# Reciprocals of the softmax turned in blocks of 32 before they are stored, and their broadcast asked for amid the next tile's transfers

**Trace summary.** One profiled execution on the slowest core, in us unless ns is written; L12 is line 12 of the kernel. 1 busy time (PEld: TensorE's weight loads), 2 busy tenths in 40 slices (PEclk: granted clock), 3 DMA queues, 4 the chain that ended last, 5 costly groups with the idle time before them and its releaser, 6 DMA issues.

```text
span 2391.0 us, 36949 instructions
## 1 busy us (share of the span) xinstructions
PE 2218.9 (93%) x10928; PEld 1852.4 (77%) x10928; DVE 1797.8 (75%) x3788; ACT 1332.0 (56%) x3700; POOL 814.4 (34%) x2053
## 2 busy tenths in 40 slices
PE   6899999999999999799988999999999999998998
PEld 5777777878787877688877787878787878786887
DVE  5887889888888888823368788888888888887132
ACT  3556566656665656543345565656665656564333
POOL 1413333333333333234514142424242424231443
PEclk8999999999999999999989999999999999999999
DMA  2675948594858594923327668585667677666223
GB/s 94 129 108 94 145 94 145 97 142 94 145 99 142 98 141 94 159 91 137 119 75 114 97 129 118 118 130 109 110 131 110 133 109 133 103 109 139 101 96 106
DMA packets 432681, 277.08 MB, mean 116 GB/s; under 512 B 104672, under 2 KB 399712, under 8 KB 428512
## 3 DMA queue, kind: packets, MB, share of 16 engines
q1 hardware_dynamic: 432480, 274.72, 61.1%
HBM read 119.12 MB, written 4.46 MB: 52 GB/s over the span
## 4 chain that ended last, share of the span: by engine, by line
PE 61%; DVE 12%; SPq 10%; issue 7%; DMA 4%; ACT 3%; POOL 3%; DVEq 0%; ACTq 0%; POOLq 0%
PE out_ps L410 11%; SPq L281 9%; PE out_ps L422 9%; PE score_ps L396 7%; PE qkv_ps L373 5%; PE score_ps L484 5%; PE qkv_ps L484 5%; PE even_ps L373 4%; PE third_ps L396 3%; DVE probs L806 3%; DVE probs L817 3%; PE qkv_ps L374 3%; DVE pT_lo L829 3%; PE even_ps L500 2%; PE even_ps L374 2%
## 5 line engine op out<-in xcount | busy, mean ns | idle before, releaser
L572 ACT ACTIVATE probs<-probs,low_min 128x896 f32<-128x896 f32 (+7 forms) x512 | 395.6, 782 | 147.5 <-DVE low_min L806 145.3
L829 DVE TENSOR_TENSOR pT_lo<-pT_lo,pT_hi 128x512 fp32r<-128x512 f32 x576 | 373.0, 686 | 116.0 <-ACT pT_hi L580 115.9
L580 ACT ACTIVATE pT_hi<-pT_lo 128x512 fp32r<-128x512 f32 x576 | 331.1, 624 | 141.7 <-PE out_ps L410 88.9
L817 DVE STREAM_TRANSPOSE probs<-probs 128x896 f32<-128x896 f32 (+7 forms) x512 | 372.3, 753 | 0.0
L1037 POOL TENSOR_SCALAR rs_x<-sq_sum 128x5 f32<-128x5 f32 x122 | 30.7, 251 | 935.6 <-ACT natural L548 933.8
L410 PE MATMUL out_ps<-pT_hi,kv_hi 128*128 128x512 f32 x576 | 239.7, 416 | 60.9 <-issue 44.0
L585 ACT ACTIVATE attT_hi<-att 128x512 fp32r<-128x512 f32 x128 | 81.0, 633 | 348.2 <-DVE att L837 348.2
L806 DVE CUSTOM_DVE_ANT_0 probs<-score_ps,rel_sb,slope 128x384 f32<-128x384 f32 (+5 forms) x352 | 204.0, 590 | 34.3 <-DMA pT_lo<-probs 17.6
L410 PE MATMUL out_ps<-pT_hi,kv_lo 128*128 128x512 f32 x576 | 229.1, 398 | 0.0
L410 PE MATMUL out_ps<-pT_lo,kv_hi 128*128 128x512 f32 x576 | 228.4, 396 | 0.0
L422 PE MATMUL out_ps<-o_hi,attT_hi 128*128 128x512 f32 x512 | 212.5, 415 | 9.1 <-DVE attT_lo L844 9.1
(11 more groups left out here) (201 smaller groups left out, 6073.6 us busy)
## 6 DMA issues: line engine op xcount, KB each, us to landing
qkv_raw<-w_ffn_dram SPq DMA_DIRECT2D x44, 768.0 KB, 4.2
att<-rec_out_at SPq DMA_DIRECT2D x128, 256.0 KB, 4.6
pT_lo<-probs SPq DMA_DIRECT2D x256, 128.0 KB
pT_lo<-probs SPq DMA_DIRECT2D x256, 112.0 KB
pT_lo<-probs SPq DMA_DIRECT2D x256, 96.0 KB
qkv_raw<-w_qkv_dram SPq DMA_DIRECT2D x15, 1536.0 KB
pT_lo<-probs SPq DMA_DIRECT2D x256, 80.0 KB
o_raw<-w_o_dram SPq DMA_DIRECT2D x16, 1024.0 KB, 8.2
```

The source lines that it names most:

```text
L572: act.activation(row, row, ACT.Exp, scale=-1.0, bias=low_min[:, i % 2, h, HEAD_CHUNKS[i] - 1:HEAD_CHUNKS[i]], accum_out=row_sum[:, i % 2, ...
L580: act.activation(pT_hi[:, (U * TURNS + n) % HIGH_SLOTS, :], home(i, j).bitcast(F32), ACT.Copy).then_inc(probs_high, 1)
L817: dve.transpose(row, row).then_inc(probs_turned, 1)
L829: dve.tensor_tensor(out=home(i, j), in0=home(i, j).bitcast(F32), in1=pT_hi[:, (U * TURNS + n) % HIGH_SLOTS, :].bitcast(F32), op=ALU.subtra ...
```

**Old kernel.**

| what | before |
|---|---|
| median time of 2 runs | 2395.22 us (2387.75 to 2402.68) |
| profiled execution | 2392.76 us, span 2391.0 us, mean granted TensorE clock 0.982 |
| busy: TensorE, its weight loads, VectorE | 2218.9 us (93%), 1852.4 us (77%), 1797.8 us (75%) |
| busy: ScalarE, GpSimd | 1332.0 us (56%), 814.4 us (34%) |
| DMA queue of all the kernel's transfers | 432480 packets, 274.72 MB, 61.1% of 16 engines' span |
| packets under 512 B | 104672 |
| chain that ended last | TensorE 61%, VectorE 12%, SyncE's queue 10%, issue 7%, DMA 4% |

**Reference program.**

```python
xn = _layernorm(x, axis=-1)
s = _L0_attn_ref(xn, Wq, Wk, Wv, Wo, q_norm_w, k_norm_w)
g = _silu(_L0_ffn_ref(xn, w_gate, w_up, w_down))
x = x + s * g
...
attn = jax.nn.softmax(scores + bias[None], axis=-1)
out = jnp.einsum('bkgqs,bksd->bkgqd', attn, v)
return out @ Wo.T
```

**Change tried.** VectorE writes the 4 reciprocals of a query into a tile of 32 columns that was zeroed once, and transposes it in blocks of 32x32; the result goes to DRAM as 128 runs of 128 B, where before each 4-byte element was a run of its own. The broadcast reads 4 runs of 512 B for each partition and leaves the reciprocals in the order in which `out_ps` has its columns, so that `scale_att` works on plain rows, and `high_att` and `low_att` now permute the columns. SyncE asks for the broadcast of tile i-1 between the eighth and the ninth transfer of tile i (after all 16 at the end of a row). The list `LANDS_LATE` goes away: four pieces of `pT_lo` are split early in every step, and the rest are placed anew; unit-wide, `high_k` and `low_k` for the next unit's first tile are done before the last `exp` and before the transposes; steps from `i = HT` on (before: from HT + 1) put three scores ahead of the projection, and the first unit of a row, which had put none ahead, follows the other units from step 2 on.

```diff
 HIGH_SLOTS = 4
-LANDS_LATE = range(LAG, LAG + 3)
 HOMES = 2 * TILES - 1
...
         low_min = sb("low_min", [P, 2, G, 2])
-        row_sum, rec = sb("row_sum", [P, 2, G]), sb("rec", [P, 2, G])
+        row_sum, rec = sb("row_sum", [P, 2, G]), sb("rec", [P, 2, SQUARE])
         sq_sum, rq = sb("sq_sum", [P, 2, G + 1]), sb("rq", [P, 2, G + 1])
...
         first_ps = score_ps[:, :, :].rearrange("p a n -> p (a n)")
-        rec_out_at = nc.dram_tensor("rec_out_at", (2, G, P), F32).ap()
+        rec_out_at = nc.dram_tensor("rec_out_at", (2, BLOCKS, SQUARE, SQUARE), F32).ap()
         assert HT == len(down_ps)
...
         probs_high, probs_low = sem("probs_high"), sem("probs_low")
-        rec_done, rec_out = sem("rec_done"), sem("rec_out")
+        rec_zero, rec_made = sem("rec_zero"), sem("rec_made")
+        rec_done, rec_out = sem("rec_done"), [sem("rec_out0"), sem("rec_out1")]
         weighed, att_scaled = sem("weighed"), sem("att_scaled")
...
+        def by_query(a):
+
+            return a[:, :].rearrange("p (g a n) -> p g a n", g=G, a=BLOCKS)
+
+        def by_part(a):
+
+            return a[:, :].rearrange("p (a g n) -> p g a n", g=G, a=BLOCKS)
+
         def turned_by(t):
...
             chunks = G * HEAD_CHUNKS[i] if i < TILES else 0
-            if first or not chunks:
+            if first and i < LAG or not chunks:
                 return 0, 0, chunks
-            return (SBANKS, 2 * SBANKS, chunks) if i > HT else (0, SBANKS, chunks)
+            return (SBANKS, 2 * SBANKS, chunks) if i >= HT else (0, SBANKS, chunks)
+
+        def block_of(i, a, b):
+
+            homes = pT_lo[:, HOME_AT[i]:HOME_AT[i] + i + 1, :].bitcast(F32).rearrange("p j (a n) -> p j a n", a=BLOCKS)
+            return homes[b * SQUARE:(b + 1) * SQUARE, :, a], by_chunk[i % 2][a * SQUARE:(a + 1) * SQUARE, 0:i + 1, b]
...
                     alone(rec_back[slot], (t - 1) // 2 * 16)
-                sp.dma_start(rec_out_at[slot].rearrange("g p -> p g"), rec[:, i % 2, :], allow_slow_non_contiguous=True).then_inc(rec_out, 16)
-
-            def turn_probs(U, i):
+                sp.dma_start(rec_out_at[slot].rearrange("a s n -> (a s) n"), rec[:, i % 2, :]).then_inc(rec_out[slot], 16)
+
+            def rec_home(U, i):
+
+                t = tile(U, i)
+                slot = t % 2
+                alone(rec_out[slot], (t + 1) // 2 * 16)
+                if t > 2:
+                    alone(att_split, t - 2)
+                sp.dma_start(att[i % 2][:, :].rearrange("p (a n) -> p a n", a=BLOCKS),
+                             rec_out_at[slot:slot + 1, :, 0:G, :].rearrange("o a g n -> o a (g n)").to_broadcast([P, BLOCKS, P])
+                             ).then_inc(rec_back[slot], 16)
+
+            def turn_probs(U, i, first):
...
                     alone(weighed, homes_free(U, i))
-                homes = pT_lo[:, HOME_AT[i]:HOME_AT[i] + i + 1, :].bitcast(F32).rearrange("p j (a n) -> p j a n", a=BLOCKS)
                 for a in range(BLOCKS):
+                    if a == BLOCKS // 2 and not (first and i == 0):
+                        rec_home(U - (i == 0), (i - 1) % TILES)
                     for k in range(BLOCKS):
-                        b = (a + k) % BLOCKS
-                        sp.dma_start(homes[b * SQUARE:(b + 1) * SQUARE, :, a], by_chunk[i % 2][a * SQUARE:(a + 1) * SQUARE, 0:i + 1, b]
-                                     ).then_inc(probs_back[t % 2], 16)
-
-            def rec_home(U, i):
-
-                t = tile(U, i)
-                slot = t % 2
-                alone(rec_out, t * 16)
-                if t > 2:
-                    alone(att_split, t - 2)
-                sp.dma_start(att[i % 2][:, :], rec_out_at[slot:slot + 1].rearrange("a g p -> a (g p)").to_broadcast([P, G * P])
-                             ).then_inc(rec_back[slot], 16)
+                        to, what = block_of(i, a, (a + k) % BLOCKS)
+                        sp.dma_start(to, what).then_inc(probs_back[t % 2], 16)
...
                         rec_away(U, i)
-                        turn_probs(U, i)
-                        rec_home(U, i)
+                        turn_probs(U, i, first)
+                        if last and i == TILES - 1:
+                            rec_home(U, i)
                         loads(U, i, last)
...
                 act.wait_ge(att_scaled, U * TILES + i - LAG)
-                act.activation(attT_hi[:, :], att[(i - LAG - 1) % 2][:, :], ACT.Copy).then_inc(att_high, 1)
+                act.activation(by_query(attT_hi), by_part(att[(i - LAG - 1) % 2]), ACT.Copy).then_inc(att_high, 1)
...
-                    if i not in LANDS_LATE:
-                        for j in highs[:HIGH_SLOTS]:
-                            high_probs(V, p, j)
-                        highs = highs[HIGH_SLOTS:]
+                    for j in highs[:HIGH_SLOTS]:
+                        high_probs(V, p, j)
+                    highs = highs[HIGH_SLOTS:]
                     for h in heads[:ahead // 2]:
...
                     heads = heads[ahead // 2:]
-                    if first:
+                    if not between:
                         turned()
...
                             high_w(U + 1, c)
-                    if not first:
+                    if between:
                         turned()
-                    if i in LANDS_LATE:
+                    if i == 0 and not first:
                         for j in highs:
...
                         highs = []
+                    if i == TILES - 1 and not last:
+                        high_k(U + 1, 0, False)
                     for h in heads[-1:]:
                         exp(U, i, h)
-                    if i == TILES - 1 and not last:
-                        high_k(U + 1, 0, False)
                     if first and i == 0 and U == 0:
...
                 if t > 2:
-                    dve.wait_ge(rec_out, (t - 2) * 16)
-                dve.reciprocal(rec[:, i % 2, :], row_sum[:, i % 2, :]).then_inc(rec_done, 1)
+                    dve.wait_ge(rec_out[t % 2], (t - 1) // 2 * 16)
+                dve.reciprocal(rec[:, i % 2, 0:G], row_sum[:, i % 2, :]).then_inc(rec_made, 1)
+                dve.wait_ge(rec_made, t)
+                dve.transpose(rec[:, i % 2, :], rec[:, i % 2, :]).then_inc(rec_done, 1)
...
                 dve.wait_ge(rec_back[t % 2], ((t - 1) // 2 + 1) * 16)
-                scaled = att[(t - 1) % 2][:, :].rearrange("p (g a n) -> p g a n", g=G, a=BLOCKS)
-                dve.tensor_tensor(out=scaled, in0=out_ps[:, :].rearrange("p (a g n) -> p g a n", g=G, a=BLOCKS), in1=scaled,
+                dve.tensor_tensor(out=att[(t - 1) % 2][:, :], in0=out_ps[:, :], in1=att[(t - 1) % 2][:, :],
                                   op=ALU.mult).then_inc(att_scaled, 1)
...
                 dve.wait_ge(att_high, t)
-                dve.tensor_tensor(out=attT_lo[:, :], in0=att[(t - 1) % 2][:, :], in1=attT_hi[:, :].bitcast(F32),
+                dve.tensor_tensor(out=by_query(attT_lo), in0=by_part(att[(t - 1) % 2]), in1=by_query(attT_hi).bitcast(F32),
                                   op=ALU.subtract).then_inc(att_split, 1)
...
+            dve.memset(rec[:, :, :], 0.0).then_inc(rec_zero, 1)
+            dve.wait_ge(rec_zero, 1)
             dve.wait_ge(first_x_in[0], 16)
...
                     heads = list(range(G)) if chunks else []
-                    if i not in LANDS_LATE:
-                        for j in lows[:HIGH_SLOTS]:
-                            low_probs(V, p, j)
-                        lows = lows[HIGH_SLOTS:]
+                    for j in lows[:HIGH_SLOTS]:
+                        low_probs(V, p, j)
+                    lows = lows[HIGH_SLOTS:]
                     if first and i == 0:
...
                             low_k(N, n, first)
-                    if i in LANDS_LATE:
-                        for j in lows[:2]:
-                            low_probs(V, p, j)
-                        lows = lows[2:]
                     if not (first and i <= LAG):
...
                         add_y(U, i, first)
-                    if i in LANDS_LATE:
-                        for j in lows:
-                            low_probs(V, p, j)
-                        lows = []
                     for k in range(between, chunks):
...
                             low_x(0, t)
-                    if ahead:
-                        for j in lows:
-                            low_probs(V, p, j)
-                        lows = []
+                    early_lows = i if i == 1 or first else len(lows)
+                    for j in lows[:early_lows]:
+                        low_probs(V, p, j)
+                    lows = lows[early_lows:]
+                    if i == TILES - 1 and not last:
+                        low_k(U + 1, 0, False)
                     for h in heads:
...
                         if h == G - 1:
-                            if i == TILES - 1 and not last:
-                                low_k(U + 1, 0, False)
                             reciprocals(U, i)
```

**Outcome.** New time over old: 0.963, so faster.

| what | before | after |
|---|---|---|
| median time | 2394.73 us (8 runs) | 2307.82 us (9 runs) |
| ratio to before | 1 | 0.963 (0.9613 to 0.9648) |
| span of the profiled execution, mean granted clock | 2391.0 us, 0.982 | 2301.2 us, 0.989 |
| chain: TensorE, VectorE, SyncE's queue, DMA | 61%, 12%, 10%, 4% | 83%, 5%, 3%, 1% |
| DMA queue of the kernel's transfers | 61.1% | 48.2% |

The account below looks back on a forecast made before the run. The prediction took TensorE and VectorE as close to full, both waiting every few steps for the probabilities to come home. It summed 2395 - 60 (waits ended) + 7 (added VectorE work) = 2342 us, range 2290 to 2396.

Parts of the forecast that it names:

- The store holds up the block transfers: In the DMA engines after each tile: the reciprocals' write costs 3 to 4 us in front of the tile's 16 transfers.
- Some 3 us sooner: Blocks of each tile land some 3 us sooner, as 65536 elements of 4 B become 16384 runs of 128 B.
- The gain bounded by the waits: Waits of ScalarE and VectorE for blocks and TensorE for the next unit's keys total 82 us; 60 us taken as gain.
- The new order held to be a risk: The old order hid some late pieces; with blocks landing sooner, the simpler order should hold; no separate gain was given.
- The strongest way to the other side: Steps 2 to 4: early splits stall in-order engines behind late blocks, 1 us in each of 48 steps, leaving 2400 us.
- The broadcast's place and SyncE's wait: In SyncE's queue: the change ends the wait for the store ahead of the broadcast; no separate size was given.
- VectorE's added work: On VectorE per tile: a 32-column transpose under 0.27 us and the wait before it, perhaps 20 us total, a third showing.
- faster by over 2%: Whole kernel: outcome given a chance of 0.54, against 0.40 for within 2% and 0.06 for slower.

**Why the prediction was right in direction and too small in size.**

**The main cause.** The old store wrote the reciprocals of a tile as 512 elements of 4 B, and packets of the block transfers that were in flight with them took up to 6 us, where their median is 33 ns. So a tile's blocks were all there 15.4 us after its last transpose (median), and with the new store alone 12.5 us. The new order of the engines' work uses blocks that come early. Neither half is worth much without the other: with the new store alone the kernel took 2376 us (ratio 0.992), with the new order alone 2366 us (0.987), with both, the broadcast left where it had been, 2302 us (0.961). About half of these 92 us comes from the two going together. That the elements of 4 B are what matters was shown by adding them back as a store that nobody reads: with both parts in place that took the ratio from 0.961 to 1.021 (2302 and 2472 us, on different chips).

**The store holds up the block transfers: right, but not after every tile.** The prediction read from the DMA view that after each tile the store keeps the engines busy for 3 to 4 us, ahead of the transfers, while they move 4 to 16 GB/s. The view shows one such stretch, which belongs to a store asked for just before it; behind the four stores asked for within it there is none, and the 4 GB/s stand in a slice with idle engines. In that stretch the engines' share, bytes and clock from 626 to 630 us are (us, busy us of TensorE, its loads, VectorE, ScalarE, GpSimd with counts, clock, DMA share, GB/s; a share can pass 1, as a packet's whole time counts where it begins):

```profile
626.00:627.00 1.00, 1.00 (x8) 0.86 (x7) 1.00 (x3) 1.00 (x2) 0.00 (x0) 1.00 1.17 7
627.00:628.00 1.00, 1.00 (x6) 0.84 (x5) 1.00 (x3) 1.00 (x10) 0.00 (x0) 1.00 1.02 9
628.00:629.00 1.00, 1.00 (x7) 0.79 (x7) 1.00 (x3) 0.59 (x5) 0.49 (x1) 1.00 1.12 11
629.00:630.00 1.00, 1.00 (x8) 0.87 (x7) 1.00 (x3) 0.64 (x2) 0.67 (x4) 1.00 1.72 24
```

Four microseconds of fully busy DMA engines at 7 to 24 GB/s. Over the whole kernel the packets of 512 B that took over 500 ns sum to 4944 us, on average 2.4 us of all 16 engines per tile: under 1 us for 41 of the 128 tiles and over 3 us for 48. They begin amid the block transfers, a median of 5.2 us after the first was asked for. "Some 3 us sooner" came true for the store by itself (15.4 to 12.5 us); in the whole change it is 1.6 us (13.8 us), since the moved broadcast takes 1.3 us of it back. The time from a tile's last transpose to its first split tells more of the order than of the store: for tile 0 it is 23.4 us before, 22.9 us with the new store alone, 18.4 us with the new order alone and 16.5 us after. The Trainium skill, in "DMA: Bandwidth & Descriptors", under "Rules for kernel authors", says that a non-contiguous last dimension becomes one descriptor per element; the trace agrees, with 49152 fewer packets under 512 B, which is 65536 elements less 16384 runs.

**The gain bounded by the waits: the step that failed in size.** The prediction took 60 us out of 82 us of waits: ScalarE 45.8 us and VectorE 17.6 us for blocks, TensorE 18.7 us for keys. The list was no bound: 87 us were won, and the largest of these waits is still there. ScalarE waits 45.7 us for blocks after the change; with the broadcast put back behind the 16 transfers it waits 9.6 us, and the kernel is no slower (2302 us), so the length of this wait does not tell its price. With the new order and the old store it is 130.9 us. VectorE's 17.6 us are gone. The earlier keys are worth 1.07 us per unit in the trace, about 15 us over the 14 boundaries between units of the two rows; the measured times do not show it apart (with the keys late again the ratio is 0.9605 against 0.963). A list of waits tells what the present order suffers, and says little of what another order could do once blocks come early.

**The new order held to be a risk: wrong.** The prediction counted the order as something given up and hoped that the simpler one "should hold". It was a gain. Without the new store it brought 28 us, with it 74 us (from 2376 to 2302 us). In the kernel after, taking away the scores ahead in step 4 and in the first units gave 2347 us, and splitting late in steps 2 to 4 again gave 2339 us (ratios 0.972 and 0.969 against 0.963). Each lengthened the same two steps: step 4 went from 12.86 to 13.8 us and step 6 from 16.98 to 18.1 us. In each VectorE came back into the chain that ended last, with 18% and 19% where the kernel after has 5%, and ScalarE's wait for the scores to which VectorE adds the bias rose from 93.7 us to 144.3 and 131.4 us. TensorE's wait for a bank of scores that VectorE had still to read fell from 40.9 to 14.0 us with the whole change, but neither of the two brought it back (15.6 and 14.9 us); store and order took 11 to 12 us off it each when alone (29.6 and 29.0 us). The first 13 steps of the two rows, which the sum left out, gave 16.3 and 17.5 us.

**The strongest way to the other side: the waits came, the loss did not.** The fear was that engines that split early stand behind blocks that land late, which would leave 2400 us. With the old store ScalarE's wait for blocks does rise, from 45.8 to 130.9 us, and step 1 of a unit is 0.84 us longer, and yet the new order alone took 2366 us, less than before. The 2426 us with the old store in the rest of the change are no sign of it either: that kernel differs from the one with 2366 us only in the broadcast's place.

**The broadcast's place and SyncE's wait: no gain.** The prediction credited the change with the end of SyncE's wait for the store ahead of the broadcast. That wait was 10.4 us in all, and it is gone with the new store alone, the broadcast unmoved. With the new store and order, and the broadcast put back behind the 16 transfers, the kernel took 2302 us, which can't be told from 2308 us. The move cuts the broadcast's lead, the time from its asking to its use, from 16.6 to 8.1 us, which is harmless while it lands in 5.1 us; with the old store the move cost 60 us.

**VectorE's added work: about half more than taken.** The transpose took 0.211 us, 27 us in all, within its bound of 0.27 us, and the wait for the reciprocal before it 4 us, against an estimate of 20 us together. How much of it shows in the time was not measured; VectorE's share of the chain fell all the same.

**The number.** The sum of 2342 us was 34 us too high. The time lies within the range given, which was wide enough to hold no change at all. That "faster by over 2%" came true is in part luck: 63 of the 82 us of waits were waits for blocks that the store held up, and the new store alone gave 17 us, under 2%; the order, counted as a risk, made the rest. The store and the moved broadcast with the old order were not run together.

**What to carry to other kernels.**

When a transfer is made cheaper, look for the places where the order of work had been arranged around its lateness; here the order was worth 28 us without the cheaper transfer and 74 us with it. Price a store by what it does to the packets in flight beside it, not by its bytes: 2 KB per tile in single elements held back 256 KB to 2 MB of blocks, and 16 KB in runs of 128 B did not. And give a broadcast that is asked for later only the lead that its landing time allows, with the transfers ahead of it counted.

**What the runs showed of the hardware.**

The elements of 4 B look cheap in their own records: a median of 9 ns each, and 76 us of the span of 16 engines for all packets of 4 B in the kernel before, where the kernel after still has 24 us. What is long are the packets of 512 B in flight with them. Counted from the packet records of the profiled executions:

| kernel | packets of 512 B that took over 500 ns | their time, us summed over engines |
|---|---|---|
| before | 4332 | 4944 |
| new order alone | 4167 | 4697 |
| new store alone | 105 | 65 |
| after | 100 | 61 |
| new store and order, old place, with the idle store | 6306 | 8245 |

The median of all packets of 512 B is 33 ns. Of the 4332 long ones, 3723 had a packet of 4 B begin on one of the 16 engines while they were under way (the records don't tell which engine), and of the 100 after the change 43. The 4944 us are 12.9% of the span of 16 engines, most of what the queue's share lost. The Trainium skill, in "DMA: Bandwidth & Descriptors", under "Specifications", says that below 512 B the engine does a read-modify-write. These traces show the delay of the neighbours and not its mechanism; and the 16384 runs of 128 B, which are below that bound too, did no such harm (100 long packets against 4332).

A second thing was there before and after: `low_att` on VectorE took 0.69 us as a rule, but 32 of its 128 executions before and 17 after took more than 0.9 us, up to 2.35 us, and each of these overlapped a long subtraction on GpSimd. It cost VectorE 38 us before and 16 us after, about 22 us of busy time less. The place where this differs is step 6: in the ten middle units of the table `low_att` was that long there 9 times before, 10 times with the new store alone, without the scores ahead and with the late splits, and once after; step 6 took 17.6 to 18.1 us in those four kernels and 17.0 us after. (With the new order alone it was 10 times, but for 1.2 us on average instead of some 2.1 us, and step 6 took 17.35 us.) The Trainium skill, in "SBUF — State Buffer", under "Terms", describes a port pair that VectorE and GpSimd lock for a whole instruction; the overlap agrees with it. No run here moved the one against the other, so how much of step 6 this costs isn't shown.
